# Layer norms from a sum of squares alone, after centring the weights on chip

## The edit

The columns of the weights that end norms 2, 4, 5 and 6 (`xw1`, `W_out_sb`, `wo_sb`, `fm`) and the bias rows have their mean over the output features subtracted once, in the preparation, on VectorE. Their outputs, and the residuals that are already normalised, then have mean zero in each row. For these four norms ScalarE takes the squares of a tile with a sum along the row (the epsilon enters as the bias), GpSimd the power, and no shift is formed. Norms 1 and 3 stay on `bn_stats`. The scale in the feed-forward layer is spread by four transposes of a column broadcast along the free axis, without GpSimd's diagonals. All four order tables are new.

```diff
+SHIFTED = {1: 0, 3: 1}
...
                 p = take("scale")
+                side.wait("scale", 1)
                 for t in range(NT):
-                    side.wait("diag", t + 1)
-                    last = pe.matmul(p[:, t * P:(t + 1) * P], ones[:], diag[s][:, t, :], start=True, stop=True)
+                    last = pe.transpose(p[:, t * P:(t + 1) * P], amax2[s][:, 3, t:t + 1].broadcast_to([P, P]), ident)
                 fill("scale", last)
...
+                def squares(n, tile, ready_half, to):
+
+                    for h in range(2):
+                        ready_half(h)
+                        for t in (2 * h, 2 * h + 1):
+                            ins = act.activation(to[:, t, :], tile(t), ACT.Square, bias=eps_bias[:], scale=D ** -0.5,
+                                                 accum_out=vareps[s][:, t:t + 1])
+                        done(ins, "var", s)
+                        yield
...
+                            ins = act.activation(to[:, t, :], res[s][:, t, :], ACT.Copy, scale=rstd[s][:, t:t + 1])
...
+                def normalise_sums(n, name, to):
+
+                    yield from squares(n, lambda t: res[s][:, t, :], lambda h: side.read(f"{name}.{h}"), to)
+                    yield from normalise(n, to)
...
+                    yield from squares(n, tile, lambda h: side.full(f"{name}.{h}"), to)
                     for h in range(2):
                         side.wait("rstd", 2 * n - 1 + h)
-                        side.wait("shift", 2 * n - 1 + h)
...
-                for t in range(NT):
-                    done(pool.tensor_scalar(diag[s][:, t, :], ident, amax2[s][:, 3, t:t + 1], 1.0,
-                                            ALU.mult, ALU.mult), "diag", s)
-                yield
...
+            def centre(w, sums, signal):
+
+                k = step(1, vec.tensor_reduce(sums, w, AX, ALU.add))
+                need(1, k)
+                k = step(1, vec.tensor_scalar(sums, sums, -1.0 / D, None, ALU.mult))
+                need(1, k)
+                if len(w.shape) == 2:
+                    return step(1, vec.tensor_scalar(w, w, sums, None, ALU.add))
+                for i in range(w.shape[1]):
+                    ins = vec.tensor_scalar(w[:, i, :], w[:, i, :], sums[:, i:i + 1], None, ALU.add)
+                ins.then_inc(signal, 1)
...
                 job_end(vec.tensor_tensor(xw1[:], two(p), eye_sb[:], ALU.add))
+                wait_job_read(vec, "w1T")
+                centre(xw1[:], colsum[:, 0:KD], xw1_centred)
                 yield
...
+                vec.wait_ge(w_loaded["W_out"], 16)
+                centre(W_out_sb[:], colsum[:, KD:KD + KI], W_out_centred)
+                yield
+                vec.wait_ge(w_loaded["attn"], 3 * 16)
+                centre(wo_sb[:], colsum[:, KD + KI:2 * KD + KI], wo_centred)
+                yield
                 p = job("kT")
...
                 job_end(vec.scalar_tensor_tensor(fm[:], two(p), 1.0 / D, eye_sb[:], ALU.mult, ALU.add))
+                wait_job_read(vec, "fM")
+                centre(fm[:], colsum[:, 2 * KD + KI:3 * KD + KI], fm_centred)
                 yield
...
-                yield from layer_sums(1, "o", xin[s])
-
-                yield from bank_sums(2, "e")
+                yield from layer_norm(1, lambda t: res[s][:, t, :], first_sums)
...
-                yield from layer_sums(4, "j", xn[s])
+                yield from layer_sums("j", xn[s])
...
-                yield from layer_sums(5, "k", xn[s])
-
-                yield from bank_sums(6, "m")
+                yield from layer_sums("k", xn[s])
```

More of the change, by code:

```diff
@@ L57 @@
 READER = dict(JOBS)
-POOL_CONSTS = 10
+POOL_CONSTS = 11
+SHIFTED = {1: 0, 3: 1}
 U_ORDER = (0, 2, 1, 3)
@@ L77 @@
     "rstd": 12,
-    "shift": 12,
+    "shift": 4,
     "xn_even": 8,
@@ L89 @@
     "scale": 1,
-    "diag": NT,
     "scaled": len(POOL_SCALES),
@@ L102 @@
     "pe":
[L103 to L106, removed]
+        "100100101010100100101111111111010001100101101110011000011111111100111001001010001101100000000011"
@@ L107 @@
+        "010010111101100000001000100011100000011000001111001001100011111010001111001001011011110110000011"
+        "110100101111101000100110101111010111101011000001000111001111110100001100001000110000101110111100"
+        "00000010100001011111101001110010000101111101111111101111111001111011111110111110",
     "act":
-        "010101000010001011111000000110000110011011001101010000010011111011111111110100000101111001001000"
-        "000100000001010011111001111111111100001110101010111011001110110111001110011000010010001100011111"
@@ L110 @@
-        "011001110011000001011010001001101001001011011111011111111000000010001001011100100011101111101010"
-        "01001110110110011010100110011000011001110110110001111001011",
+        "010001010000011011110100000001100011011110010010000110001001101111101111111111011000001110110100"
+        "010000000000000000100110011100101100010011001110110111001110010110101001000011001010001100111100"
+        "011001001011001100110000110001110111010010110101101111111100011000111111011100100100010110101000"
@@ L112 @@
+        "00100000000010010011111110001110111111001011111010111111101110110001101111101111110001111",
     "dve":
[L113 to L116, removed]
@@ L117 @@
-        "011011011101100100000010101001001011011111111111100100000001000000010001110111111111111100101000"
-        "1111010101001110100000011011101100010000101111111010000011111101",
+        "000100001100001110010101111100110000010111110010000001110000111101010011011101001111101010100000"
+        "111010110101000100110100101000000110111111101101010100101010010011101101111111111001000000000100"
+        "000110101101111110110011111100101001110000011110000100000001011100001000100000000001100001111000"
@@ L119 @@
+        "101110010111000101000111101001000000000011111111111111110101010010100101100101010111111111110101"
+        "001100110111001000000110111111111100101011111111011100000100110110101001111111100110111000000101"
+        "1111001000001000101011111101101101111110110111010000011100110100",
     "pool":
-        "000000110000110000000111111111110101110100000000010001000001111010001111111111111111110000001110"
-        "100000110100101111000000001111111111000110011101001000111000100110001101001111011111000011110011"
@@ L122 @@
-        "01",
+        "000000110000100000010111011111111110111010000010000000010001110000111111111111111111000000000000"
+        "0000000000111100111111110001011101001011111001000000000000111111111111111111111100001111000111",
 }
@@ L155, in build @@
         ternary_ready = sem("ternary_ready")
+        xw1_centred = sem("xw1_centred")
+        W_out_centred = sem("W_out_centred")
+        wo_centred = sem("wo_centred")
+        fm_centred = sem("fm_centred")
         rows_split = sem("rows_split")
@@ L173, in build @@
         magicneg = sb("magicneg", [P, 1])
+        eps_bias = sb("eps_bias", [P, 1])
+        colsum = sb("colsum", [P, 3 * KD + KI + 2])
         w_in_hi = sb("w_in_hi", [P, KD, 4, P], F32R)
@@ L242, in build @@
         hq = [carve(s, 8 * S, KM, S, dt=BF16) for s in range(SLOTS)]
-        diag = [carve(s, 12 * S, NT, P) for s in range(SLOTS)]
         colmax = [sb(f"colmax{s}", [P, 2, S]) for s in range(SLOTS)]
@@ L676, in batch @@
                 yield from transpose_x("x2", xn[s], lambda t: wait_xn(1, t))
-                wait_job_read(pe, "w1T")
+                pe.wait_ge(xw1_centred, 1)
                 pe.wait_ge(rows_loaded[0], 3 * 16)
@@ L723, in batch @@
                         yield
-                pe.wait_ge(w_loaded["W_out"], 16)
+                pe.wait_ge(W_out_centred, 1)
                 yield from project_chunks("j", y4[s], W_out_sb, KI, lambda k: side.wait("y", k + 1))
@@ L768, in batch @@
                 yield from transpose_x("oT", o5[s], lambda t: side.read(f"pv.{t}"))
+                pe.wait_ge(wo_centred, 1)
                 yield from project_halves("k", wo_sb, lambda h: side.read(f"oT.{h}"), rows3[:, B + 1, :])
                 yield from transpose_x("x6", xn[s], lambda t: wait_xn(4, t))
-                wait_job_read(pe, "fM")
+                pe.wait_ge(fm_centred, 1)
                 yield from project_halves("m", fm, lambda h: side.read(f"x6.{h}"), rows3[:, B + 2, :])
@@ L840, in normalise, with tile @@
                         side.wait("rstd", 2 * n - 1 + h)
-                        side.wait("shift", 2 * n - 1 + h)
                         t = 2 * h + 1
-                        done(act.activation(to[:, t, :], res[s][:, t, :], ACT.Identity,
-                                            bias=shift[s][:, t:t + 1], scale=rstd[s][:, t:t + 1]), "xn_odd", s)
+                        if n in SHIFTED:
+                            side.wait("shift", 2 * SHIFTED[n] + 1 + h)
+                            ins = act.activation(to[:, t, :], res[s][:, t, :], ACT.Identity,
+                                                 bias=shift[s][:, t:t + 1], scale=rstd[s][:, t:t + 1])
```

(50 more changed lines are left out.)

## What the kernel has to compute

```python
def _layernorm(x, axis=-1, eps=1e-05):
    m = jnp.mean(x, axis=axis, keepdims=True)
    v = jnp.var(x, axis=axis, keepdims=True)
    return (x - m) / jnp.sqrt(v + eps)

# six sub-layers; the numbers are those of the norms in the kernel
# 1  x + L0 attn : w_in, 3-tap conv, gates, long convolution, w_out, b_out
# 2  L0 xattn    : part1 = x W1^T, part2 = mean over ctx of ctx W2^T, + b   (x is added in the kernel as W1^T + I)
# 3  x + L0 ffn  : act_quant per row, ternary w1, 3-tap conv, silu, act_quant per row, ternary w2
# 4  x + L1 attn : W_in, a * sigmoid(g), 4-tap conv, silu, W_out
# 5  x + L1 xattn: 16 heads of 16, softmax over 64 context rows, Wo, bo
# 6  L1 ffn      : real(ifft(fft(x) @ w_freq)) + bias                        (x is added in the kernel as M + I)

def act_quant(x):
    scale = 127.0 / jnp.clip(jnp.max(jnp.abs(x), axis=-1, keepdims=True), 1e-05)
    return jnp.clip(jnp.round(x * scale), -128, 127) / scale
```

## Where the time went without the edit

| | before |
|---|---|
| median of three runs | 498.24 us |
| the profiled execution, and its span | 498.1 us, 496.3 us |
| TensorE (PE) busy | 398.7 us, 80% |
| VectorE (DVE) busy | 373.9 us, 75% |
| ScalarE (ACT) busy | 220.6 us, 44% |
| GpSimd (POOL) busy | 199.4 us, 40% |
| chain of waits | PE 55%, DVE 29%, POOL 6%, ACT 4%, issue 3% |
| mean granted TensorE clock | 0.909 |

### Its profile

The page is one execution under the profiler, slowest core; times in us unless marked ns, Lnnn a source line. Parts: engine busy times, 40 slices in busy tenths (PEclk is TensorE's granted clock), DMA queues, the critical chain, the costliest instruction groups (busy, mean ns, idle before and its releaser), DMA issues.

```text
span 496.3 us, 6039 instructions
## 1 busy us (share of the span) xinstructions
PE 398.7 (80%) x2064; PEld 315.5 (64%) x2064; DVE 373.9 (75%) x758; ACT 220.6 (44%) x378; POOL 199.4 (40%) x226
## 2 busy tenths in 40 slices
PE   2859998565697689999998979764354999899995
PEld 1638886454485468778786857553233888677883
DVE  2698779979899874865766778899989658656663
ACT  4413355332473155655445352835301454455434
POOL 4531625136157735410117284310728688300032
PEclk9979998975988889999999998957766999999999
DMA  5991100010000000000010100000000000000002
GB/s 147 241 314 57 44 1 0 2 42 1 1 0 0 1 0 1 1 2 1 0 44 1 44 1 1 0 1 1 0 1 0 1 0 1 1 0 1 1 2 85
DMA packets 17374, 12.92 MB, mean 26 GB/s; under 512 B 6759, under 2 KB 16320, under 8 KB 17344
## 3 DMA queue, kind: packets, MB, share of 16 engines
q1 hardware_dynamic: 16880, 12.32, 8.1%
q10 hardware_dynamic: 144, 0.20, 0.6%
q0 software_dynamic: 320, 0.02, 0.0%
HBM read 10.23 MB, written 2.10 MB: 25 GB/s over the span
## 4 chain that ended last, share of the span: by engine, by line
PE 55%; DVE 29%; POOL 6%; ACT 4%; issue 3%; DMA 1%; SPq 0%; POOLq 0%; ACTq 0%; DVEq 0%
PE bank L636 9%; PE bank L601 7%; PE bank L617 6%; PE bank L745 5%; PE bank L763 5%; PE bank L583 4%; DVE colmax L1360 4%; PE bank L693 4%; PE bank L667 3%; PE bank L753 3%; PE bank L734 3%; DVE stats L1238 3%; DVE pad L1351 2%; DVE pad L1355 2%; DVE arena L1386 2%
## 5 line engine op out<-in xcount | busy, mean ns | idle before, releaser
L999 POOL TENSOR_TENSOR rstd<-vareps,halfneg 128x2 f32<-128x2 f32 x48 | 34.4, 717 | 175.3 <-DVE vareps L1247 174.9
L583 PE MATMUL bank<-eye_sb,xn 128*128 128x128 f32 x128 | 22.1, 304 | 20.0 <-POOL xn L1006 19.9
L1425 DVE TENSOR_REDUCE smax<-bank 128x8 f32<-128x512 f32 x32 | 22.0, 688 | 20.5 <-PE bank L745 20.3
L843 ACT ACTIVATE xn<-res,shift,rstd 128x256 f32<-128x256 f32 x32 | 19.1, 596 | 35.0 <-DVE shift L1231 34.9
L583 PEld LDWEIGHTS bank<-eye_sb,xn 128*128 128x128 f32 x128 | 17.1, 159 | 27.4 <-issue 26.0
L745 PE MATMUL bank<-kbd,arena 128*128 128x512 f32 x64 | 33.9, 617 | 0.1
L763 PEld LDWEIGHTS bank<-vbd,arena 128*128 128x128 f32 x256 | 31.4, 192 | 3.0 <-issue 2.1
L1412 DVE SCALAR_TENSOR_TENSOR arena<-pad,acs,arena 128x512 f32<-128x512 f32 x32 | 27.7, 873 | 7.2 <-POOL arena L1084 6.7
L908 ACT ACTIVATE pad<-bank,fc,fcs 128x512 f32<-128x512 f32 x32 | 24.5, 770 | 15.9 <-PE bank L693 15.7
L763 PE MATMUL bank<-vbd,arena 128*128 128x34 f32 x256 | 31.1, 269 | 0.0
L617 PE MATMUL bank<-W_out_sb,arena 128*128 128x256 f32 x128 | 30.7, 391 | 0.2 <-ACT arena L936 0.2
(11 more groups left out here) (188 smaller groups left out, 1090.4 us busy)
## 6 DMA issues: line engine op xcount, KB each, us to landing
xin<-in_x_dram SPq DMA_DIRECT2D x4, 512.0 KB, 4.1
arena<-in_L_ffn_w_dram SPq DMA_DIRECT2D x2, 1024.0 KB, 9.0
out_dram<-arena SPq DMA_DIRECT2D x8, 256.0 KB, 2.1
pad<-in_L_attn_W_in_dram SPq DMA_DIRECT2D x2, 512.0 KB, 6.1
arena<-in_L_attn_w_in_dram SPq DMA_DIRECT2D x2, 256.0 KB, 4.9
arena<-in_L_xattn_W_dram SPq DMA_DIRECT2D x1, 512.0 KB, 4.0
W_out_sb<-in_L_attn_W_out_dram SPq DMA_DIRECT2D x1, 512.0 KB, 5.6
arena<-in_dft_dram SPq DMA_DIRECT2D x2, 256.0 KB, 5.6
```

Of the source, the lines that this page charges most:

```text
L583: last = pe.transpose(p[:, k * D + t * P:k * D + (t + 1) * P], src[:, 2 * h + t, k * P:(k + 1) * P], ident)
L999: done(pool.tensor_tensor(rstd[s][:, 2 * h:2 * h + 2], vareps[s][:, 2 * h:2 * h + 2], halfneg[:, 0:2], ALU.pow), "rstd", s)
```

## Measured

The kernel now needs 3.2% less time.

The changed kernel takes 481.75 us (median of four runs, 481.60 to 481.98) against 497.58 us for the kernel before in the same comparison: a ratio of 0.9676, 95% interval 0.9646 to 0.9705, or 15.8 us less. The profiled execution has a span of 480.0 us.

The account below looks back on a forecast made before the run. It held that no single engine bounds the kernel: the chain of waits is 55% TensorE and 29% VectorE. Its sum was 498.2 - 11 - 7 + 5 = about 485 us, range 473 to 498.

Parts of the forecast that it names:

- 11 us gained in VectorE's queue: Four of six norms: some 46 us of VectorE busy time freed, about a quarter, 11 us, expected to reach the end.
- 7 us gained in spreading the scale: Scale's spread: dropping four GpSimd diagonals a batch and their handover saves about 2.3 us, three of four times on the path.
- 5 us lost to the centring: Setup: centring four weights adds an estimated 9 us where VectorE is already 90% busy, 5 us of it on the path.
- the latency of a norm's half hardly moves: Norms: statistics, aggregates, variance and shift take about 1.4 us, two squares 1.2 us; GpSimd's power stays.
- That they were untouched: Long maxima, which with convolutions fill VectorE when it is the bound: the change was said to leave them untouched.
- The case named for a slower kernel: Squares queue in ScalarE's fixed order, setup work delays TensorE, orders fit worse: about 503 us; chance of slower 0.18.
- the setup's full 9 us: Setup, in the slower case: the centring's estimated 9 us of VectorE work is lost in full, not just 5 us.
- the 38 us of the forecast: ScalarE gains 64 squares of about 0.6 us, 38 us; at 44% busy it was said to have room.

## Review

### Why the prediction was right in its sum and not in its steps

The kernel works on two batches at a time, in two slots, in two rounds, and every engine takes the work of both slots in one fixed order, given by a table; a norm goes in two halves of the rows. The forecast was 485 us, from 11 us gained in VectorE's queue, 7 us gained in spreading the scale and 5 us lost to the centring; measured were 481.75 us, 15.8 us less than before. The main cause: the change shortens two chains in every batch, the norm's and the scale's, and takes work out of the way of other work on VectorE, and the new order tables turn that into less idle time of TensorE (97.6 us before, 80.5 us after, at nearly equal busy time). Neither does it alone. The new work in the old tables took 503.1 us, and 492.6 us once the squares were given good places in ScalarE's order; with VectorE's sums of two norms and the scale's diagonals put back, the new tables took 500.2 us; both together take 481.75 us, against 497 to 498 us before. Tables refitted to the old work alone were not run, so what refitting by itself can bring stays open.

- **The norms: the queue was right, its price and the latency were not.** The prediction let a quarter of 46 us of freed VectorE time reach the end and held that the latency of a norm's half hardly moves. With the sums of norms 4 and 5 put back on VectorE, half of the moved work, the kernel took 491.8 us, 10.1 us more, for 18.0 us more of VectorE's busy time: over half of it reached the end, in an order made without it. The wait is in VectorE's queue: in the last batch's norm 4 the first half's sums held up a product of the other slot, for which TensorE then waited 1.38 us, and the second half's addition, so that the power on the second half started 1.2 us later after the first residual (4.54 against 3.36 us). The lag grew in such steps of 1.5 to 2.6 us at four of the eight such norms, 8.5 us together, and hardly at the other four. The sums of norms 2 and 6 were not put back apart.

The latency did move, by the dropped shift above all: in the last norm 5, from the start of a half's addition to GpSimd's normalisation it is 3.67 us before, 2.85 us without the shift but with the sums on VectorE (474.52 to 477.37 us), and 2.70 us in the change. Before:

```profile
478.89 0.69 DVE L1256 TENSOR_TENSOR res<-bank,xn 128x512 f32<-128x512 f32 x1 [2.38 <-PE bank L601]
...
482.56 0.55 POOL L1006 TENSOR_SCALAR xn<-res,rstd,shift 128x256 f32<-128x256 f32 x1 [0.93 <-DVE shift L1231]
```

and after:

```profile
464.85 0.69 DVE L1303 TENSOR_TENSOR res<-bank,xn 128x512 f32<-128x512 f32 x1 [2.54 <-PE bank L605]
...
467.55 0.48 POOL L1034 TENSOR_SCALAR xn<-res,rstd 128x256 f32<-128x256 f32 x1
```

In the stretch that the long maxima fill (3.7 us each on VectorE, in the feed-forward layer), freed time bought nothing: in the old orders, with VectorE's busy time down from 373.9 to 346.5 us, the four maxima of the second round still took 36.9 us from the first's start to the last's, against 37.2 us before. That they were untouched the prediction had said; that an order can set them apart it had not.

- **The scale: right mechanism, one batch too few.** Expected were 2.3 us on three of four batches, 7 us. From the reciprocal to the copy of the scale it took 13.3 us over the four batches before and 3.7 us after, 9.6 us less, 2.4 us a batch. With the diagonals put back the kernel took 493.3 us, 11.6 us more: the same way took 15.4 us, of which 4.5 us was GpSimd's lateness in an order made without the diagonals, and the kernel's lag behind the change grew at each of the four spreads, by 2.0 to 3.8 us. So all four lie on the path in the new orders.

- **The centring: oversized.** Expected were 5 us. Without it the kernel took 480.75 us, 1.0 us less. The setup is in fact 3.4 us late at about 94 us, but most of that is given back in the second round: the lead of the kernel without centring falls from 3.5 us at 291 us to 1.4 us at 372 us.

- **The orders: counted as a risk, not as a term.** The case named for a slower kernel, squares queued behind other work in ScalarE's fixed order, at about 503 us, is what the new work does in the old tables: 503.1 us; in the last batch's norm 4 the squares began 4.7 us after their first input was there, behind the other slot's work. That the number agrees is luck, as it had the setup's full 9 us in it, of which 1.0 us was measured. A forecast by durations took the orders as given. They were refitted, and this is worth 10.9 us beyond the best that the old ones gave here (492.6 to 481.75 us). In the trace the second-round maxima of the two slots no longer meet: before, TensorE idled 26 us in 45 us there at a mean granted clock of 0.70; after, its clock is 0.84 and 0.96 in the two stretches that hold them. The distance is not enough: in the new tables with both old parts put back the maxima stand as far apart, and the kernel took 500.2 us. How much of the 10.9 us is the distance, given the shorter chains, and how much local fit stays open; one misfit of the old tables is that their transposes wait in TensorE's order (8.4 us for the four spreads instead of 3.7 us).

That the forecast sum came near the measured one is in part luck, with errors on both sides: 11, 7 and 5 us stand against some 10 us for half the moved sums alone, 9.6 to 11.6 us for the scale and 1 us for the centring. These do not add up term by term: the two parts put back together cost 18.5 us, not 21.7 us, and their worth holds in the new orders only.

The Trainium skill, in "Perfetto Trace Analysis", section "Optimization Strategy", says that a kernel whose most-contended engine changes over time may gain from interleaving those regimes. The trace is in keeping with it and no proof: a stretch bound by VectorE (43.0 of 45 us) was two slots in the same regime, and the faster kernel has them apart, but so has the one that took 500.2 us. The same page, section "Optimizing Scalar/DVE Operations", holds that work may be moved to ScalarE when VectorE is saturated. Here the move paid where other work stood behind it on VectorE (10.1 us for the sums of two norms); the stretch that the maxima fill kept its length.

### What to carry to other kernels

When work is moved between engines with fixed orders, the orders must be refitted before the move is judged: the same move read 503.1, 492.6 and 481.75 us in three orders. Price a move by what stands behind the moved work in its engine's order, a second half or the other stream, and by the handovers it drops, rather than by the busy time it frees: of 18 us of VectorE's work put back at eight norms, the half at four of them cost 8.5 us and the half at the other four next to nothing. And if two streams are merged, look for stretches in which both need the same engine; work freed elsewhere does not shorten them.

### What the runs showed of the hardware

A square with a sum lasts no longer than a normalising pass without a shift, 0.50 us for 128x256, but the read of the accumulator behind it (0.19 us) overlaps only in part: squares start 0.49 us apart, and two such passes in a row in the changed kernel start 0.40 us apart:

```profile
431.31 0.49 ACT L848 ACTIVATE xn<-res,eps_bias 128x256 f32<-128x256 f32 x1
431.71 0.19 ACT L848 ACTIVATION_READ_ACCUMULATOR xn<-res,eps_bias 128x1 f32 x1
431.80 0.49 ACT L848 ACTIVATE xn<-res,eps_bias 128x256 f32<-128x256 f32 x1
```

(the new work in the old orders, timeline). The 64 squares take 30.8 us busy, 33.6 us with their reads, instead of the 38 us of the forecast.

The new orders have a price that the diff does not show: exponentials and the Silu of layer 4 now alternate on ScalarE, and it loads tables eleven times instead of seven, 1.28 us each, 5.1 us more of its time. With the new work in the old orders it stayed at seven. Its groups after are `ACT_TABLE_LOAD` x5 at the exponential and x3 at the Silu of layer 4; before:

```profile
L952 ACT ACT_TABLE_LOAD x3 | 3.8, 1283 | 0.1
...
L936 ACT ACT_TABLE_LOAD x1 | 1.3, 1283 | 0.0
```

The Trainium skill, in "ScalarE activation tables: per-element evaluation and per-set limits", section "What a function is on this engine", gives 1283 ns for such a load between functions of different sets; the rows have the same number.

VectorE's product over a 128x512 tile took 0.68 us at 367.4 us of the kernel before, while GpSimd made its diagonals, and 1.79 us at 371.9 us there with GpSimd's own product over tiles beside it. In the change one took 1.79 us as well:

```profile
380.57 2.94 POOL L1091 TENSOR_TENSOR arena<-arena,colmax 128x512 f32<-128x512 f32 x2 [0.53 <-ACT colmax L940]
380.59 1.79 DVE L1429 TENSOR_TENSOR arena<-arena,colmax 128x512 f32<-128x512 f32 x1 [1.45 <-ACT colmax L940]
```

In both kernels each of these tiles that took over 0.8 us had such a product of GpSimd beside it, though two in the kernel before took 0.69 and 0.68 us with one beside them (at 164.5 and 377.2 us). The mean of the 16 tiles rose from 0.99 to 1.17 us, which gives back 2.9 us of the busy time that the move took off VectorE.
